# Output projection of a ViT layer by high and low parts in the one-pass type

## What was changed

`wo` is split into a high part in fp32r (made by ScalarE) and the low remainder (VectorE), kept side by side in `wohl`. `zt` is written as fp32r by ScalarE's copy, and VectorE subtracts it from PSUM to make `zl`. The projection is then, for each of six chunks, one product of the high values with both weight parts (384 columns) and one of the low values with the high weights (192 columns). VectorE adds the two halves of the result and the residual. Two working tiles of the experts, `w1f`, move to the place of `xpar`, which makes room.

```diff
@@ ScalarE, before the attention loop
                 for s in range(2, NT):
                     tokens_high(s - 2)
+                    if s == FIRSTS + 1:
+                        act.wait_ge(ld_wo, 16)
+                        act.wait_ge(wlo_done, 12)
+                        act.wait_ge(const_dve, 1)
+                        act.wait_ge(bhl_w, 32)
+                        nc.scalar.copy(wohl[:, :, 0, :], wo[:, :, :]).then_inc(woh_done, 1)
@@ VectorE
+                def wo_low():
+                    dve.wait_ge(woh_done, 1)
+                    nc.vector.tensor_tensor(wohl[:, :, 1, :], wo[:, :, :], wohl[:, :, 0, :].bitcast(fp32), ALU.subtract).then_inc(wol_done, 1)
+
+                def z_low(t):
+                    j = t % 2
+                    if t == 0:
+                        dve.wait_ge(wol_done, 1)
+                    for part, (b, c0, n) in enumerate(((6, 0, 4), (5, 4, 2))):
+                        dve.wait_ge(zt_out, 2 * t + part + 1)
+                        nc.vector.tensor_tensor(zl[:, c0:c0 + n, :].rearrange("p c t -> p (c t)"), bank[b][:, 0:n * TT],
+                                                zt[j][:, c0:c0 + n, :].bitcast(fp32).rearrange("p c t -> p (c t)"),
+                                                ALU.subtract).then_inc(zl_done, 1)
@@ VectorE, o_out
-                    nc.vector.tensor_tensor(h2[j][:, :], bank[o_bank(t)][0:TT, 0:D], res[t], ALU.add).then_inc(h2_done, 1)
+                    link(nc.vector.tensor_tensor(h2[j][:, :], bank[o_bank(t)][0:TT, 0:D], res[t], ALU.add))
+                    nc.vector.tensor_tensor(h2[j][:, :], bank[o_bank(t)][0:TT, D:2 * D], h2[j][:, :], ALU.add).then_inc(h2_done, 1)
@@ VectorE, order of the loop and after it
                 for i in range(LASTP):
                     t0, t1 = 2 * i, 2 * i + 1
+                    if i >= 1:
+                        z_low(t0 - 1)
                     sub_max(t1)
                     if i == 0:
+                        wo_low()
...
                         norm_probs(t1)
+                    z_low(t0)
                     if i >= 1:
                         route(i - 1)
...
+                z_low(NT - 3)
                 dve.wait_ge(tables, 1)
...
                 norm_probs(NT - 1, lambda: o_norm(NT - 3))
+                z_low(NT - 2)
                 o_out(NT - 2)
...
                 o_norm(NT - 2)
+                z_low(NT - 1)
                 add_bias(0, 0, 0)
@@ TensorE, pt_job
-                        pe.wait_ge(zt_out, 2 * t - g)
+                        pe.wait_ge(zl_done, 2 * t - g)
@@ TensorE, o_job
-                    pe.wait_ge(zt_out, 2 * t + 2)
+                    pe.wait_ge(zl_done, 2 * t + 2)
...
                     for c in range(HC):
-                        last = mm(bank[o_bank(t)][0:TT, 0:D], zt[j][:, c, :], wo[:, c, :], start=(c == 0), stop=(c == HC - 1))
+                        mm(bank[o_bank(t)][0:TT, 0:2 * D], zt[j][:, c, :], wohl[:, c, :, :].rearrange("p n d -> p (n d)"),
+                           start=(c == 0), stop=(c == HC - 1), skip_group_check=True)
+                        last = mm(bank[o_bank(t)][0:TT, 0:D], zl[:, c, :], wohl[:, c, 0, :], start=False, stop=(c == HC - 1),
+                                  skip_group_check=True)
@@ TensorE, ahead of the attention loop
-                pe.wait_ge(ld_wo, 16)
+                pe.wait_ge(wol_done, 1)
```

More of the change, by code:

```diff
@@ L83, in vit_tower_kernel @@
         XP = 4 * NPAD
+        W1N = F + F // 2 + KH
+        with nc.sbuf_tensor("w1f0", [P, W1N], fp32) as w1f0, nc.sbuf_tensor("w1f1", [P, W1N], fp32) as w1f1:
+            pass
         xpar = sb("xpar", [P, XP])
@@ L98, in vit_tower_kernel @@
             pass
-        W1N = F + F // 2 + KH
         w1x = sb("w1x", [P, E, W1N])
-        w1f = [sb(f"w1f{v}", [P, W1N]) for v in range(2)]
-        sb("w1_rest", [P, WB - (E + 2) * W1N - 48])
+        w1f = [w1f0, w1f1]
+        wohl = sb("wohl", [P, HC, 2, D], fp32r)
+        sb("w1_rest", [P, WB - E * W1N - 2 * HC * D - 48])
         NX, KH0 = 4, 2
@@ L128, in vit_tower_kernel @@
         assert at <= WB
-        wo = sb("wo", [P, HC, D])
+        with nc.sbuf_tensor("wo", [P, HC, D], fp32) as wo:
+            pass
+        zl = sb("zl", [P, HC, TT], fp32r)
+        sb("wo_rest", [P, HC * (D - TT)])
         gw0, gw1 = sb("gw0", [P, E]), sb("gw1", [D1 + 1, E])
@@ L185, in vit_tower_kernel @@
             sbb("pt_rest", [P, NG * 448 - 6 * D])
-            zt = [sbb(f"zt{j}", [P, HC, TT]) for j in range(2)]
+            zt = [sbb(f"zt{j}", [P, HC, TT], fp32r) for j in range(2)]
             h2 = [sbb(f"h2{j}", [TT, D]) for j in range(2)]
@@ L240, in vit_tower_kernel @@
             ld_wtop, ld_wlow, ld_wo = semb("ld_wtop"), semb("ld_wlow"), semb("ld_wo")
+            woh_done, wol_done, zl_done = semb("woh_done"), semb("wol_done"), semb("zl_done")
             ld_bqkv, bhl_done, bhl_w, bhl_in = semb("ld_bqkv"), semb("bhl_done"), semb("bhl_w"), semb("bhl_in")
```

## The program it belongs to

```python
z = jnp.einsum('bhqk,bkhe->bqhe', pattern, v)
attn_out = jnp.einsum('bqhe,hed->bqd', z, W_O) + b_O
...
h = h + _L0_attn_ref(_layernorm(h, axis=-1), ...)
h = h + _L0_ffn_ref(_layernorm(h, axis=-1), ...)
```

## Baseline

| what | value |
|---|---|
| time, median of 3 runs | 551.54 us (549.98 to 552.58) |
| profiled execution, its time and its span | 551.03 us, 549.3 us |
| TensorE busy | 529.1 us (96%) |
| VectorE busy | 342.2 us (62%) |
| ScalarE busy | 257.0 us (47%) |
| TensorE clock granted, mean | 0.993 of full |
| TensorE's share of the chain that ended last | 82% |

### Profiler output for the unedited kernel

How to read it: one execution, slowest core, us unless ns; L and a number is a source line. 1 busy time by engine, 2 the same in 40 slices (tenths; PEclk the granted TensorE clock), 3 DMA queues, 4 the chain that set the end, 5 groups by cost and what they waited for, 6 DMA issues and landing times.

```text
span 549.3 us, 13734 instructions
## 1 busy us (share of the span) xinstructions
PE 529.1 (96%) x4707; PEld 499.2 (91%) x4708; DVE 342.2 (62%) x1007; ACT 257.0 (47%) x671; POOL 184.4 (34%) x211
## 2 busy tenths in 40 slices
PE   8999999999999999999999999899999999999991
PEld 7989989999999999999999988889999999999981
DVE  3896778686776867697876785564444444444430
ACT  1453355555555445555455454344444444444440
POOL 6332100142414142241414145753333333333332
PEclk9999999999999999999999999999999999999997
DMA  8872191010101010110104531343232223232221
GB/s 325 203 280 85 30 298 30 7 27 19 30 12 33 7 34 16 24 29 20 34 7 108 216 130 32 73 89 45 45 53 43 43 41 46 42 45 42 45 30 14
DMA packets 31307, 37.51 MB, mean 68 GB/s; under 512 B 8442, under 2 KB 27160, under 8 KB 30744
## 3 DMA queue, kind: packets, MB, share of 16 engines
q1 hardware_dynamic: 18714, 23.46, 15.0%
q0 software_dynamic: 11968, 8.09, 10.9%
q10 hardware_dynamic: 576, 5.31, 2.6%
HBM read 25.93 MB, written 10.83 MB: 67 GB/s over the span
## 4 chain that ended last, share of the span: by engine, by line
PE 82%; DVE 9%; DMA 3%; issue 2%; ACT 2%; DVEq 1%; POOL 0%; SPq 0%; POOLq 0%; ACTq 0%
PE bank L1299 15%; PE bank L1124 12%; PE bank L1281 10%; PE bank L1100 8%; PE bank L1218 7%; PE bank L1286 6%; PE bank L1140 5%; PE bank L1203 4%; PE bank L1159 4%; PE bank L1191 4%; PE bank L1152 2%; DVE rinv L794 1%; DVE pr L797 1%; DMA out<-yout,idx 1%; DMA wb<-in_tok_wt 1%
## 5 line engine op out<-in xcount | busy, mean ns | idle before, releaser
L480 POOL DMA_INDIRECT out<-yout,idx x44 | 70.5, 1602 | 117.7 <-ACT yout L611 60.6
L604 ACT ACTIVATE hidt<-bank,w1f 128x128 f32<-128x128 f32 x264 | 73.1, 375 | 66.5 <-PE bank L1286 66.5
L1299 PE MATMUL bank<-w2s,hidt 128*128 x528 | 97.4, 334 | 0.8 <-DVE ysum L959 0.8
L1299 PEld LDWEIGHTS bank<-w2s,hidt 128*128 128x128 f32 x528 | 84.7, 190 | 6.1 <-issue 1.2
L432 POOL DMA_INDIRECT queue<-xr,sli x44 | 63.5, 1443 | 64.5 <-issue 62.4
L1124 PE MATMUL bank<-xpar,wpq 128*128 128x222 f32 (+1 forms) x660 | 83.0, 279 | 0.3 <-issue 0.2
L1124 PEld LDWEIGHTS bank<-xpar,wpq 128*128 128x128 f32 (+1 forms) x660 | 76.7, 191 | 1.9 <-ACT qk L561 0.5
L959 DVE TENSOR_TENSOR ysum<-bank,b2s 128x192 f32<-128x192 f32 x44 | 15.7, 358 | 97.6 <-PE bank L1299 97.4
L1281 PE MATMUL bank<-x,w1f 128*128 128x128 f32 x528 | 66.3, 275 | 0.4 <-DVE pr L782 0.4
L1281 PEld LDWEIGHTS bank<-x,w1f 128*128 128x128 f32 x528 | 62.5, 192 | 0.7 <-issue 0.6
L561 ACT COPY qk<-bank 128x444 f32<-128x444 f32 x66 | 35.0, 530 | 56.0 <-PE bank L1124 55.9
(11 more groups left out here) (185 smaller groups left out, 806.9 us busy)
## 6 DMA issues: line engine op xcount, KB each, us to landing
wb<-in_xt SPq DMA_DIRECT2D x10, 666.0 KB, 7.0
xq<-queue SPq DMA_DIRECT2D x44, 97.0 KB, 2.0
w1x<-in_w SPq DMA_DIRECT2D x1, 3072.0 KB, 11.9
w2s<-in_w ACTq DMA_DIRECT2D x1, 2880.0 KB, 10.3
out<-h SPq DMA_DIRECT2D x21, 83.2 KB
w2s<-in_w ACTq DMA_DIRECT2D x1, 1728.0 KB, 6.6
w1x<-in_w SPq DMA_DIRECT2D x6, 256.0 KB, 11.0
wb<-in_w_qkv SPq DMA_DIRECT2D x1, 1152.0 KB, 10.1
```

What stands on the lines that cost most here:

```text
L480: nc.gpsimd.indirect_dma_start(out=acc[:, :], out_offset=bass.IndirectOffsetOnAxis(idx[u][:, :], 0), in_=yout[u][:, :], in_offset=None, bo ...
L604: last = nc.scalar.activation(hidt[v][:, c, :], bank[1 + 2 * v + c % 2][:, c // 2 * P:(c // 2 + 1) * P], ACT.Gelu, bias=w1f[v][:, F + F // ...
L1299: last = mm(bank[y_bank(t)][:, 0:D], hidt[u % 2][:, k, :], w2_f[:, bass.ds(e * (KH * D) + k * D, D)], start=(k == 0), stop=(k == KH - 1))
```

## A guess before measuring

It took TensorE as hardly ever waiting in the attention stage; 551.5 + 5 (start) + 4.5 (pairs, the 5.5 us saving eaten inside) + 1 (end) was given as about 561 us, range 555 to 566, slower at 0.89.

## On the chip

New time over old: 1.040, so slower.

The changed kernel takes 573.23 us (median of 4 runs, 570.74 to 575.43) against 550.76 us before (4 runs): the ratio is 1.040, with a 95% interval from 1.035 to 1.046. It is slower by 22.5 us. The profiled execution of the changed kernel has a span of 569.0 us, 19.7 us more than the 549.3 us of before, and the traces are compared by these spans. It is the fastest of the four executions (570.74 us).

What follows compares the result with a forecast made beforehand.

Steps and rivals of the forecast that it cites:

- The products: Projection: six pairs of 384 and 192 column products take about 1.65 us, saving 0.25 us per tile, 5.5 over 22.
- The start: Before the attention loop: TensorE waits for the weights' low part behind tile 1's maxima; 5 us lost, once.
- The loop: Later tile pairs: transposes wait for VectorE's low part; about 0.5 us per pair, 4.5 us in nine, product savings included.
- The end: Last tile but one: its projection waits until the last tile's probabilities are normalised; about 1 us lost.
- the terms, 551.5 + 5 + 4.5 + 1: Whole kernel: 551.5 plus losses at start (5), in nine pairs (4.5) and at end (1), given as about 561 us.

## Looking back

### Why it is slower, and why the prediction was right in direction and too small

The changed kernel is 22.5 us slower. The main cause: at three places TensorE has to wait for a low part that VectorE makes late in its fixed order, 19.6 us in all (5.6 at the start of the attention loop, 10.6 in the pairs of tiles, 3.4 at the end), and behind four of these waits it runs at half clock for 3 to 6 us, which costs up to 7.7 us more. The shorter products give back 5.5 us. Together that is 21.8 us by these rows, for 19.7 us between the two profiled spans and 22.5 us between the medians. Moving the wait at the start, the place of the end's subtraction, and one job each in TensorE's and GpSimd's order (ScalarE's copies following TensorE's), with the same products and the same operations on VectorE, brought the time from 573.2 to 551.6 us, equal to before (ratio 1.0005, 0.9986 to 1.0025). It is not faster than before, as 5.3 us of waits for low parts are left in it, nearly the 5.5 us that the products save.

Point by point:

- The products were forecast to save 0.25 us per tile. They did: from a projection's first product to the next job it was 1.95 us before and is 1.62 to 1.70 us where the clock is full. The forecast took the weight loads' rows for it, which kept the products' pace (1.91 us there). The Trainium skill's page "FP8 and Floating Point Precision", section "TensorE Precision Notes", says that a true fp32 product is four passes through the array; as an estimate by that page, with 4 x 192 columns per chunk before and 384 + 192 now, three quarters of the time would be left. The trace shows 1.70 of 1.95, or 0.87, and the measurement decides.
- The start was forecast at 5 us lost. The loop's first product of probabilities and values came 5.5 us later (at 82.79 instead of 77.25 us). The wait of 5.6 us and 1.3 us at half clock behind it (6.54 instead of 5.22 us for the same jobs) make 6.9; from this go 0.6 us that TensorE waited there before as well, and 0.8 us by which it came there earlier (70.7 instead of 71.5, the transposes' start less their wait). Moving that wait to the first projection alone took the kernel from a span of 569.0 to 562.4 us. Right in mechanism; the half clock was not in it.
- The loop was forecast at 4.5 us: VectorE's added operations were to hold up the transposes by half a microsecond in each of nine pairs. It cost 9.2 us. In an ordinary pair the step was nearly right: 24.91 us instead of 24.52, 0.4 us more. What failed is that all nine pairs were taken as alike. In two of them VectorE prepares the experts' early counts or tables between the residual addition and the low part; there TensorE waited 2.4 us, lost the full clock, and the pairs took 28.06 and 28.12 us where before they took 24.85 and 24.87. These two alone are 6.5 of the 9.2 us.
- The end, where the projection of the last tile but one has to wait for the last tile's normalisation, was put at 1 us, with no figure of a trace behind it; it cost 4.8 us. The term was mis-sized: the projection waited 3.4 us for a subtraction that stands behind the last normalisation, and at half clock its products then took 3.15 us instead of 1.70. Putting the subtraction ahead of that normalisation's multiplication alone halved the wait to 1.64 us, and the kernel took 569.6 us.
- No term of the sum was for the clock. All waits were priced as if TensorE went on at full speed behind them. By the profiled executions the three places cost 19.5 us where 10.5 were forecast, and the half clock is up to 7.7 of the missing 9.0 us.
- The rest of the 12.2 us between 561 and 573.2 is no step of the mechanism: the terms, 551.5 + 5 + 4.5 + 1, add up to 562 and not to 561, and the profiled execution of the changed kernel is 2.5 us below the median, a difference that no trace shows.

The explanation with which the experiments began was too simple as well. Making the low part earlier in VectorE's order, ahead of the routing of the pair before, took the waits of the transposes away but for the first pair's and gained nothing (573.1 us): routing ended later, GpSimd's four scattered sends started later, and the reciprocal root behind them became what TensorE waited for (ordinary pairs of 25.48 us). The low part and routing compete for one place in VectorE's order, and each has its own chain back to TensorE. That TensorE did another job in the meantime, and that GpSimd took the root before its last send, was needed to free the ordinary pairs (24.16 us, 0.36 below before). The price of the half clock was not tried by filling a wait with idle products, but one execution shows it: with the start's wait alone moved, two like pairs had waits of 2.37 and 2.39 us; behind the first the clock stayed at 1.00 and the pair took 26.47 us, behind the second it was 0.50 and the pair took 29.30 us. Why it fell behind one and not behind the other stays open.

### What to carry to other kernels

When a change moves work from a bound engine to one with idle time, price the new hand-overs and not the load: follow the chain from the bound engine through the helper and back to it, in every variant of the loop's body, the rare ones first, since an iteration with extra helper work can cost more than all the plain ones. A wait of TensorE also costs the stretch at half clock that may follow it, so one wait of several microseconds is dearer than the same time in short ones. If moving an operation earlier in one engine's order gains nothing, look at what it pushed later, and give the waiting engine another job instead.

### What the hardware showed that was not expected

In the profiled executions no wait of TensorE of 0.8 to 1.3 us in the attention stage was followed by a lower clock; the waits of 3.4 us (two) and 5.6 us (three) were each time. In between, like waits went both ways, as the two of 2.4 us in one execution above. Another case is the projection's wait at the end, with the low part made earlier there and the start's wait moved: behind 1.63 us the clock fell to 0.50 in the kernel in which one group of TensorE's products had been moved ahead of the transposes, and it stayed at 1.00 behind 1.64 us in the kernel in which GpSimd's reciprocal root had been moved as well. (The stretches are 326 to 329 us of the one and 322 to 330 us of the other.)
